# Reordered second attention, a rounding constant of two bit steps, and two more table pieces on GpSimd

## The diff under test

Three edits. `mx_round` gets its constant by two bit operations in one VectorE instruction, drops its separate scaling pass and adds the rest of the constant in the final sum; `mx_values` on GpSimd gets one more 128x1024 addition per chunk. Steps (4, 3) and (5, 3) of the table pieces go from ScalarE to GpSimd. The third attention is reordered: late scores come at earlier heads, four `keep_clock` matmuls are gone, the second transposition of maxima stands at the end of head 7's shifted scores, the output bias is split in two places, and the choices of pieces 2, 3 and 5, their leaves and the mask of piece 7 stand at other places.

```diff
@@ -45,6 +45,7 @@
 XPR = 3 * BC + DTR
 LN_EPS, RMS_EPS, QK_EPS = 1e-5, 1e-5, 1e-6
 EXPO = 0x7F800000
+OVER_TWO, TO_STEP, STEP_ONE = 0x40800000, 0x0B000000, 1.5 * 2.0 ** 22
 TINY = 2.0 ** -100
 ROOT_SEED = float(0x5F3759DF - (1 << 22))
 ROOT_SCALE = 0.375
@@ -336,9 +337,9 @@
 
         LN_BANK = {LN_L0: (6, 5), LN_L1: (7, 6), LN_F1: (7, 6), LN_L2: (3, 4), LN_F2: (0, 1), LN_F3: (7,)}
         X8_BANK, D0_BANK, X1_BANK, WO2_BANK, OT2_BANK, HW_BANK = (7, 6), (6, 1), (3, 2), (5, 4), (6, 7), (6, 7, 3, 2)
-        CO_BANK, HV_BANK, HV_AT = (2, 3), (6, 7), {5: 2, 7: 3}
+        CO_BANK, HV_BANK, HV_AT = (3, 2), (6, 7), {5: 2, 7: 3}
         HALF, MX_BANK = H2 // 2, (6, 1)
-        LATE_SCORES = {0: (10,), 2: (11,), 4: (12,), 5: (13,), 6: (14,), 7: (15,)}
+        LATE_SCORES = {0: (11,), 1: (12,), 2: (13,), 4: (14,), 5: (15,)}
 
         def score_bank(h):
             return 2 + h % 4 if h < HALF else (1, 5)[h % 2]
@@ -387,9 +388,9 @@
 
         QK1_AT, E1_AT, AT_AT = 12, 13, 15
         TURN_AT, TURN_LAST = {12: 0, 13: 1, 14: 2}, (3, 4, 5)
-        LEAF_AT = {0: (3, 0), 1: (3, 2), 3: (3, 3), 5: (4, 0), 7: (4, 2), 9: (4, 3), 11: (5, 0), 13: (5, 2)}
-
-        OWN_STEPS = {(i, 1) for i in range(3, LUT_PIECES)}
+        LEAF_AT = {0: (3, 0), 1: (3, 2), 5: (3, 3), 7: (4, 0), 9: (4, 2), 11: (5, 0), 13: (5, 2)}
+
+        OWN_STEPS = {(i, 1) for i in range(3, LUT_PIECES)} | {(4, 3), (5, 3)}
 
         def leaf_count(i, step):
 
@@ -546,8 +547,10 @@
                 part = raw0[:, i * QP:(i + 1) * QP]
                 to = raw0[:, :].bitcast(BF16)[:, 2 * i * QP:(2 * i + 1) * QP]
                 pool.wait_ge(mxr_done, i + 1)
+                pool.tensor_scalar(mx_c[:, :], mx_c[:, :], STEP_ONE, None, ALU.add).then_inc(mxc_used, 1)
+                pool.wait_ge(mxc_used, 2 * i + 1)
                 pool.tensor_tensor(part, part, mx_c[:, :], ALU.subtract).then_inc(mxc_used, 1)
-                pool.wait_ge(mxc_used, i + 1)
+                pool.wait_ge(mxc_used, 2 * i + 2)
                 pool.tensor_tensor(blocks(to), blocks(part), mx_s[:, i % 2].unsqueeze(2).to_broadcast([P, QP // BLK, BLK]),
                                    ALU.mult).then_inc(mxw_done, 1)
 
@@ -621,10 +624,12 @@
 
             own_leaves(3, 1)
             own_leaves(4, 1)
+            own_leaves(4, 3)
             own_leaves(5, 1)
+            own_leaves(5, 3)
+            own_leaves(6, 1)
             for t in range(NT):
                 ln_pow(LN_F2, t)
-            own_leaves(6, 1)
             own_leaves(7, 1)
             for t in range(NT):
                 ln_pow(LN_L3, t)
@@ -972,14 +977,13 @@
                 act.copy(coT[:, k, :], bank(CO_BANK[k])[:, 0:S]).then_inc(coT_done, 1)
 
             heads_turned_out(0)
-            leaves(5, 3)
+            leaves(6, 0)
             heads_turned_out(1)
             act.activation(sg0[0][:, 0:1], log2[:, 0:1], ACT.Silu)
             down_weights3_out(0)
             down_weights3_out(1)
             for t in range(NT):
                 ln_out(LN_F2, t)
-            leaves(6, 0)
             leaves(6, 2)
             silu(1, 0)
             leaves(6, 3)
@@ -1120,11 +1124,10 @@
                 part = raw0[:, i * QP:(i + 1) * QP]
                 dve.wait_ge(mxu_done, i + 1)
                 if i:
-                    dve.wait_ge(mxc_used, i)
-                link(dve.tensor_scalar(mx_c[:, :].bitcast(I32), part.bitcast(I32), EXPO, None, ALU.bitwise_and))
-                dve.tensor_scalar(part, part, 6.0, -6.0, ALU.min, ALU.max)
-                link(dve.tensor_scalar(mx_c[:, :], mx_c[:, :], 1.0, 1.5 * 2.0 ** 22, ALU.max, ALU.mult))
-                dve.tensor_tensor(part, part, mx_c[:, :], ALU.add).then_inc(mxr_done, 1)
+                    dve.wait_ge(mxc_used, 2 * i)
+                link(dve.tensor_scalar(mx_c[:, :].bitcast(I32), part.bitcast(I32), OVER_TWO, TO_STEP, ALU.bitwise_and, ALU.bitwise_or))
+                link(dve.tensor_scalar(part, part, 6.0, -6.0, ALU.min, ALU.max))
+                dve.scalar_tensor_tensor(part, mx_c[:, :], STEP_ONE, part, ALU.add, ALU.add).then_inc(mxr_done, 1)
 
             dve.wait_ge(ld_x, 16)
             for t in range(NT):
@@ -1242,10 +1245,15 @@
                 A = w2[:, i * LP:(i + 1) * LP]
                 dve.tensor_scalar(lut_b[i % 2][:, :].bitcast(I32), A.bitcast(I32), BIT_OF_BYTE, None, ALU.bitwise_and).then_inc(lut_bits, 1)
 
-            def choose(i, step):
+            def choose_last(i):
+
+                dve.copy_predicated(w2[:, i * LP:(i + 1) * LP], bit[i % 2][3], lutD[i % 2][:, :]).then_inc(lut_pick, 1)
+                dve.wait_ge(lut_pick, 7 * i + 7)
+
+            def choose(i, step, last=True):
 
                 A, D, C = w2[:, i * LP:(i + 1) * LP], lutD[i % 2][:, :], lutC[step // 2][:, :]
-                _, m1, m2, m3 = bit[i % 2]
+                _, m1, m2, _ = bit[i % 2]
                 pick_ = lambda to, m, other: dve.copy_predicated(to, m, other).then_inc(lut_pick, 1)
                 dve.wait_ge(lut_bits, i + 1)
                 if (i, step) in OWN_STEPS:
@@ -1258,8 +1266,8 @@
                     pick_((D, A)[step // 2], m2, C)
                 if step == 3:
                     dve.wait_ge(lut_pick, 7 * i + 6)
-                    pick_(A, m3, D)
-                    dve.wait_ge(lut_pick, 7 * i + 7)
+                    if last:
+                        choose_last(i)
 
             dve.wait_ge(ld_lut, 32)
             dve.wait_ge(ld_idx, 16 * 3)
@@ -1444,13 +1452,12 @@
             maxima_parts(0)
             for h in range(HALF, H2):
                 scores_max2(h)
-                if h < HALF + 3:
-                    choose(2, h - HALF)
-                elif h == HALF + 4:
-                    choose(2, 3)
-                elif h == HALF + 5:
+                if h == HALF + 1:
+                    choose(2, 0)
+                elif HALF + 3 <= h < HALF + 6:
+                    choose(2, h - HALF - 2)
+                elif h == HALF + 6:
                     lut_masks(4)
-                    choose(3, 0)
             maxima_parts(1)
 
             def normalise(g):
@@ -1463,7 +1470,7 @@
                 parts = co2[:, :, :, :].rearrange("p (h q) s d -> p q h s d", q=2)
                 dve.tensor_tensor(co[:, :, HPB * g:HPB * g + HPB, :], parts[:, :, :, 0, :], parts[:, :, :, 1, :], ALU.add).then_inc(o2_norm, 1)
 
-            for k in range(1, 4):
+            for k in range(4):
                 choose(3, k)
             lut_masks(5)
             choose(4, 0)
@@ -1474,9 +1481,12 @@
             normalise(1)
             choose(5, 0)
             choose(5, 1)
+            normalise(2)
             choose(5, 2)
-            normalise(2)
+            choose(5, 3, last=False)
             normalise(3)
+            choose_last(5)
+            lut_masks(7)
             for t in range(NT):
                 add_tile(t, wo2_mm, t + 1, bank(WO2_BANK[t])[:, 0:DIM], wo2_add)
                 dve.wait_ge(wo2_add, t + 1)
@@ -1486,8 +1496,6 @@
             for ki in range(KD):
                 last = dve.tensor_scalar(hsu[:, ki, :, :], had4[:, ki, :, :], su_ug[:, ki:ki + 1], None, ALU.mult)
             last.then_inc(dve_const, 1)
-            choose(5, 3)
-            lut_masks(7)
             choose(6, 0)
             choose(6, 1)
             gate(1, 0)
@@ -1918,11 +1926,11 @@
                     down_chunks(HV_AT[h])
             scores2(HALF)
             scores2(HALF + 1)
-            keep_clock(0, 4)
             pe.wait_ge(max2, HALF)
             keep_clock(0, 4)
             pe.wait_ge(hv_out, 3)
             maxima_transpose(0)
+            scores2(HALF + 2)
 
             def shifted(h):
 
@@ -1957,15 +1965,20 @@
                         last = pe.transpose(bank(g % 2)[:, at:at + VW], oT2[p % 2][:, j * S + q * P:j * S + (q + 1) * P], ident[0:VW, 0:VW])
                 last.then_inc(o2_mm, 1)
 
+            def output_bias(t):
+                pe.matmul(bank(WO2_BANK[t])[:, 0:DIM], pick[:, 0, :], bo2[:, :], start=True, stop=False)
+
             pe.wait_ge(mxT_done, 1)
             pe.wait_ge(ld_shift, 16)
             pe.wait_ge(v2_set, 2)
             pe.wait_ge(hv_out, 4)
             for h in range(H2):
                 if h == HALF:
-                    maxima_transpose(1)
+                    output_bias(0)
                     pe.wait_ge(mxT_done, 2)
                 shifted(h)
+                if h == HALF - 1:
+                    maxima_transpose(1)
                 for late in LATE_SCORES.get(h, ()):
                     scores2(late)
                 if h >= 2:
@@ -1987,11 +2000,10 @@
                     last.then_inc(wo2_mm, 1)
 
             values(H2 - 2)
-            for t in range(NT):
-                pe.matmul(bank(WO2_BANK[t])[:, 0:DIM], pick[:, 0, :], bo2[:, :], start=True, stop=False)
+            values(H2 - 1)
             values_turned(H2 // 2 - 2)
-            values(H2 - 1)
             heads_turned(0)
+            output_bias(1)
             values_turned(H2 // 2 - 1)
             for t in range(NT):
```

## What the kernel has to compute

```python
# first net: weights rounded to a tiny float format in blocks of 32
def _quantize_elem(x, ebits, mfrac, max_norm):       # for weights: ebits 2, mfrac 1, max_norm 6
    ax = jnp.abs(x)
    priv = jnp.floor(jnp.log2(jnp.where(ax == 0, 1.0, ax)))
    priv = jnp.maximum(priv, float(-2 ** (ebits - 1) + 2))
    scale = jnp.exp2(priv - mfrac)
    return jnp.clip(jnp.round(x / scale) * scale, -max_norm, max_norm)
...
# third attention ("second" in the kernel's names): 16 heads of 16, keys in two groups
ctx = _attn(qT, k.transpose(0, 2, 1, 3), v.transpose(0, 2, 1, 3))
ctx_dca = _attn(qT, k_dca.transpose(0, 2, 1, 3), v_dca.transpose(0, 2, 1, 3))
return (ctx + ctx_dca) @ Wo + bo
...
# third net: every weight is one of 16 table values
def _ghost_linear(x, idx, lut):
    return jnp.einsum('bsh,oh->bso', x, lut[idx])
h = jax.nn.silu(_ghost_linear(x, gate_idx, lut)) * _ghost_linear(x, up_idx, lut)
return _ghost_linear(h, down_idx, lut)
```

## The kernel as it stood

| what | value |
|---|---|
| median of 3 runs | 323.25 us (322.07 to 325.26) |
| profiled execution, its span on the slowest core | 318.94 us, 317.1 us |
| TensorE busy | 264.5 us, 83% |
| VectorE busy | 238.1 us, 75% |
| ScalarE busy | 190.1 us, 60% |
| GpSimd busy | 106.2 us, 33% |
| GpSimd subtraction of a rounding chunk, 128x1024 (line 549), x6 | mean 2.350 us |
| GpSimd leaf, 128x536 (line 619), one group of x5 | mean 1.124 us |
| chain that ended last, by engine | TensorE 36%, VectorE 30%, ScalarE 17%, GpSimd 2% |

### One profiled run, no edit

How to read it: one execution, slowest core, us unless ns; L and a number is a source line. 1 busy time by engine, 2 the same in 40 slices (tenths; PEclk the granted TensorE clock), 3 DMA queues, 4 the chain that set the end, 5 groups by cost and what they waited for, 6 DMA issues and landing times.

```text
span 317.1 us, 4006 instructions; the slowest of 8 cores (309.8 to 317.1 us)
## 1 busy us (share of the span) xinstructions
PE 264.5 (83%) x1301; PEld 180.9 (57%) x1301; DVE 238.1 (75%) x438; ACT 190.1 (60%) x394; POOL 106.2 (33%) x110
## 2 busy tenths in 40 slices
PE   7689878699399777799767898988978998898896
PEld 2374565578387565677324387755534444675385
DVE  0478969956996899867899799679974994894412
ACT  1245968377479565798644198277774866770220
POOL 2237085752873397712424400000020431311100
PEclk9996979699899957979999999999997999797999
DMA  6999600000000000075996300000520000000000
GB/s 162 316 340 343 208 2 0 0 2 0 0 0 4 0 0 1 0 278 152 295 301 255 100 2 0 0 2 0 162 104 1 1 2 0 0 0 2 0 0 17
DMA packets 8111, 24.21 MB, mean 76 GB/s; under 512 B 1790, under 2 KB 4666, under 8 KB 6076
## 3 DMA queue, kind: packets, MB, share of 16 engines
q1 hardware_dynamic: 7676, 23.10, 22.1%
q10 hardware_dynamic: 416, 0.87, 1.1%
HBM read 22.79 MB, written 1.18 MB: 76 GB/s over the span
## 4 chain that ended last, share of the span: by engine, by line
PE 36%; DVE 30%; ACT 17%; issue 9%; DMA 4%; POOL 2%; SPq 0%; POOLq 0%; DVEq 0%; ACTq 0%
DVE regS L1100 5%; PE PS L1833 5%; PE PS L1564 4%; PE PS L1944 4%; DMA regW<-in_W 4%; PE PS L1823 3%; DVE w L1249 2%; DVE regS L1249 2%; ACT regS L711 2%; POOL rk L509 2%; ACT regL L905 1%; PE PS L1622 1%; PE PS L1933 1%; PE PS L1602 1%; DVE regS L1096 1%
## 5 line engine op out<-in xcount | busy, mean ns | idle before, releaser
L1100 DVE TENSOR_TENSOR_SCAN regS<-regS 128x512 f32<-128x512 f32 x16 | 29.4, 1839 | 0.5
L502 POOL TENSOR_SCALAR veps<-mv 128x1 f32<-128x1 f32 x15 | 3.9, 259 | 67.7 <-DVE mv L1017 67.4
L692 ACT ACTIVATE regL<-regL,ls 128x256 f32<-128x256 f32 x32 | 14.7, 513 | 14.7 <-DVE ls L1054 14.7
L854 ACT ACTIVATE regS<-regS,lut,lutd 128x536 f32<-128x536 uint8 x27 | 21.6, 833 | 1.6 <-DVE w L1249 1.6
L619 POOL TENSOR_SCALAR regS<-regS,lutd,lut 128x536 f32<-128x536 uint8 x5 | 5.6, 1124 | 46.3 <-DVE regS L1249 46.3
L549 POOL TENSOR_TENSOR raw<-raw,w 128x1024 f32<-128x1024 f32 x6 | 14.1, 2350 | 20.9 <-DVE raw L1127 12.0
L643 ACT COPY xnT<-PS 128x256 f32<-128x256 f32 x11 | 4.1, 373 | 27.7 <-PE PS L1527 27.7
L1622 PE MATMUL PS<-identb 128*128 128x512 bf16 x79 | 20.3, 379 | 0.0
L1602 PE MATMUL PS<-regL 128*128 128x256 f32 x64 | 19.9, 441 | 0.4 <-ACT regL L705 0.4
L534 POOL TENSOR_TENSOR y<-y,prod 128x256 f32<-128x256 f32 x16 | 14.7, 920 | 12.8 <-DVE prod L1104 12.3
L685 ACT ACTIVATE regL<-PS,nb,rq 128x256 f32<-128x256 f32 x32 | 17.8, 559 | 1.4
(11 more groups left out here) (291 smaller groups left out, 733.7 us busy)
## 6 DMA issues: line engine op xcount, KB each, us to landing
regW<-in_W SPq DMA_DIRECT2D x4, 1024.0 KB, 19.7
regW<-in_W SPq DMA_DIRECT2D x4, 512.0 KB, 17.6
raw<-in_wg SPq DMA_DIRECT2D x2, 1024.0 KB, 15.2
raw<-in_wu SPq DMA_DIRECT2D x2, 1024.0 KB, 19.9
raw<-in_wd SPq DMA_DIRECT2D x2, 1024.0 KB, 19.6
w<-in_igu SPq DMA_DIRECT2D x1, 1376.0 KB, 7.0
regW<-in_wg SPq DMA_DIRECT2D x1, 1024.0 KB, 6.1
regW<-in_wu SPq DMA_DIRECT2D x1, 1024.0 KB, 9.8
```

The source lines that it names most:

```text
L854: last = act.activation(dst, bit[i % 2][0], ACT.Identity, bias=lut[:, 2 * leaf:2 * leaf + 1], scale=lutd[:, leaf:leaf + 1])
L1100: dve.tensor_tensor_scan(flat(hs), flat(dA[n % 2]), flat(dBu), 0.0, ALU.mult, ALU.add).then_inc(scan_done, 1)
```

## Measured

Run time went down by 2.9%.

The changed kernel takes 312.2 us (median of five runs) where the kernel before, with two further runs beside it, takes 322.07 us. The ratio is 0.9709, 95% interval 0.9664 to 0.9753: faster by 2.9%. The profiled execution went from 318.94 us (span 317.1 us) to 312.47 us (span 310.7 us).

A forecast was written before the change was run, and what follows sets the result against it. Bounds: VectorE's rounding and GpSimd's scales in the first attention, TensorE held up by ScalarE and late maxima in the third, VectorE's choices behind it. 1.5 + 0.9 + 3 + 2.4 = 7.8 us, 7.2 taken: 316 us, range 312 to 320.5.

The forecast's parts named there:

- The rounding: First attention: one VectorE pass of 0.61 us dropped per chunk, GpSimd's added pass of 1.5 to 2.1 us mostly hidden; saves 1.5 us.
- Four clock-keeping matmuls less: Third attention: four of eight clock-keeping matmuls (1.89 us) go, ahead of a transposition whose input was ready; saves 0.9 us.
- The waits in the first eight heads: Third attention: TensorE's waits of 1.80 us (late choice) and 0.84 us (late maxima, copy behind 1.3 us) shrink; saves 3 us.
- The granted clock: Third attention: some of the half-clock stretch behind the first wait, counted inside the 3 us, with no size of its own.
- Behind the attention: Third net: piece 5's last choice and piece 7's mask (2.75 us) leave VectorE's pace-setting stretch, ScalarE loses leaves; saves 2.4 us.
- GpSimd's added leaves: They slow VectorE's copies beside them, so of the summed 7.8 us only 7.2 us is taken.
- The way to the other side: First attention: GpSimd's six added passes all land on the chain, 8 us lost, time about 324 us; no separate chance given.

## Looking back

### Why the prediction was right on the whole and wrong in one sign

The main cause of the faster kernel is the third attention with the choices that run beside it: its stretch from the first scores to the residual sum went from 48.4 us to 43.0 us on the mean core, and the third net behind it from 22.2 us to 19.9 us. The rounding edit worked against it. The forecast was 316 us with a range of 312 to 320.5 us; 312.2 us lies at its lower end.

- **The rounding was forecast to save 1.5 us, and it lost about 2 to 3 us.** This is the step that failed. The forecast took GpSimd's added pass at 1.5 to 2.1 us, from a leaf of another shape and type whose mean of 1.12 us mixed 0.79 us alone with up to 1.63 us beside VectorE's copies, and called the pass mostly hidden. It took 2.78 us for each of six chunks, longer than the two-input subtraction of the same size behind it (2.36 us), and GpSimd's share of the chain went from 2% to 15%. VectorE's gain was a pass of 0.69 us (median) per chunk. The first attention and net took 156.2 us instead of 153.1 us on the mean core; with the rounding alone put back as it was they took 154.0 us, where four other kernels with the added pass took 155.7 to 156.7 us, and the step from the second to the third key sums fell from 30.8 us to 27.4 us on seven of eight cores. On the slowest core this gain was not resolved. The Trainium skill's GPSIMD Engine Reference (Engine selection) advises VectorE for elementwise work on a tile, with GpSimd about twice as slow on two inputs and roughly at line rate on one. The trace agrees with the advice (VectorE's sum of two 128x1024 inputs takes 1.24 us), and it decides against the second half: the one-input addition was on average GpSimd's slowest pass of the three.
- **Four clock-keeping matmuls less: 0.9 us forecast, 0.77 us measured** (first scores to first transposition of maxima, 8.02 to 7.25 us; no run put these matmuls back).
- **The waits in the first eight heads: 3 us forecast, 4.6 us measured.** Waits were the cause, as forecast, but the size was too low and they are not separate. 4.19 us came between the first transposition of the maxima and the first normalisation, 0.45 us behind it. The forecast had added two waits of TensorE (1.80 us, and 0.84 us with the copy behind it) as if each stood alone. The runs show a ring: ScalarE's leaf waits for a choice of VectorE, TensorE's values wait for the exponential behind the leaf, and VectorE's next maximum waits for scores behind the values. From the first transposition to the residual sum, where TensorE runs the same 192 matmuls in every one of these kernels, the time was 40.3 us before and 35.7 us changed. With TensorE's order alone put back it was 46.1 us, longer than before, and the kernel took 323.3 us; with the choices and leaves alone put back 38.7 us; with both put back 40.2 us, and the kernel took 317.2 us. So neither order has a price of its own, and only the two that fit each other give the whole gain.
- **The granted clock was counted only loosely.** Between the two transpositions of maxima its mean was 0.90 before, 1.00 after, and 0.77 with TensorE's order alone put back. Four matmuls of the values take 1.05 us at the upper of its two levels and 1.92 us at the lower. It fell behind a wait of TensorE of 3.5 us in one run and behind waits of 1.2 and 0.8 us in another, and stayed up behind one of 1.33 us in the changed kernel. With both orders put back, three cores kept it at 0.97 to 0.99 up to the residual sum and still took 39.7 to 40.0 us there, TensorE being idle for 6.5 us instead of 3.0 us. So at nearly the same clock the orders are worth about 4 us, most of it waiting. Before, TensorE was idle for 4.9 us there at a clock of 0.92 to 0.96, which reads as slower matmuls filling a part of the waits.
- **Behind the attention: 2.4 us forecast, 2.23 us measured in the third net,** and a further 0.63 us between its two residual tiles. The size fits, but two causes made it where the forecast counted one (it also named ScalarE's leaves, of which no part shows). On cores whose clock stayed at 1.00 the net took 22.0 us before and 19.9 us changed, and 21.1 us with the last choice of piece 5 and the mask of piece 7 alone moved back. So these two are worth 1.2 us there, for 0.6 us that the attention ahead pays, and VectorE sets the pace. The other 0.9 us come from GpSimd's leaves of piece 6, which the change puts ahead of the normalisation: before, they ran beside VectorE's second normalisation (0.90 us, 0.41 us without them) and held up the choices. That is read from the rows, no run undid it alone. The step between the residual tiles takes 4.65 us at a granted clock of 0.63 to 0.65, as on three of eight cores before, and 2.98 us at 1.00, as on all cores now; with the choice and the mask moved back five cores took 4.7 us or more.
- **GpSimd's added leaves were allowed 0.6 us of harm, and did 0.3 us:** put on ScalarE again, they left the third attention at 42.6 us instead of 43.0 us. The forecast had VectorE's copies slowed by them, but the copies took 1.20 us with and without them, beside the other leaves that GpSimd has there. A mask of VectorE beside them takes 0.88 us, and 0.44 us without them. The Trainium skill's SBUF — State Buffer (Who interferes with whom) says that VectorE in a two-port mode and GpSimd hold the port pair they share one at a time, the other waiting; the mask's rows agree.
- **The total came out larger than its parts, and that 316 us came near is in part luck.** The forecast summed to 7.2 us. The parts measured make 4.4 us on the mean core (5.2 us without the first stretch, which lies ahead of the changed code), and the medians differ by 9.9 us. The rounding's wrong sign was made up by the attention's waits and by a scatter that the forecast did not count: the cores lie closer together (the slowest 2.3 us above the mean core, 4.3 us before), and the profiled run of the kernel before was one of its quickest (mean core 312.8 us, others 313.2 to 316.0 us). Three of its cores lost 1.7 us each to the lower clock in the step between the residual tiles; the rest of the scatter was not taken apart.

The way to the other side that was named, all of GpSimd's passes on the chain, was real in kind: the first attention and net lost 2.2 us to it by the run that put the rounding back, 3.15 us against the kernel before, where 8 us had been feared. The 324 us given for it should read 325 us by the forecast's own terms (323.25 + 8 - 0.9 - 3 - 2.4).

### What to carry to other kernels

When three engines take turns in short slots, follow the order of each through the others before moving one of them: a slot that is too early on one engine is a wait on the next, and undoing one half of a good reorder can cost more than undoing all of it (46.1 against 40.2 us here). Work moved to an idle engine is paid by its own measured duration at that shape and type, and by what stands behind it in that engine's order, here a scale that the whole attention needs. Where an engine idles in front of a residual sum, it can take on preparation for the next stage for little (here 0.6 us).

### What was not expected of the hardware

- GpSimd's addition of a constant to 128x1024 f32 took 2.77 to 2.79 us in all six places, also where VectorE was nearly idle; its two-input subtraction of that size took 2.35 to 2.37 us, and its 128x536 leaf, from bytes, 0.79 us where nothing else ran beside it.
- Putting back only TensorE's order of late scores made the kernel about 11 us slower than with the whole change (323.3 against 312.2 us, on different chips) although it moves no work between engines: 10.4 us of it lie between the first transposition of the maxima and the residual sum of the third attention (46.1 against 35.7 us for the same 192 matmuls), at a granted clock of 0.85 to 0.93 instead of 1.00.
